# The value product of an attention loop: one matmul of 512 query columns per head and key step in place of two of 256

**Profiler page.** How to read it: one execution, slowest core, us unless ns; L and a number is a source line. 1 busy time by engine, 2 the same in 40 slices (tenths; PEclk the granted TensorE clock), 3 DMA queues, 4 the chain that set the end, 5 groups by cost and what they waited for, 6 DMA issues and landing times.

```text
span 2695.2 us, 53820 instructions
## 1 busy us (share of the span) xinstructions
PE 2386.4 (89%) x19632; PEld 1441.8 (53%) x19632; DVE 2053.6 (76%) x3149; ACT 1720.4 (64%) x2439; POOL 576.5 (21%) x562
## 2 busy tenths in 40 slices
PE   1689998998998998998998999975399999999993
PEld 0333433433433443343343343364399999999993
DVE  3677887886886887787787789266388989988885
ACT  0056666675675676666666677832388888888881
POOL 3011021021021021022022000257322222222222
PEclk6588999998998998998999899976699999999997
DMA  3101001001001001001001010023555555545435
GB/s 126 46 23 41 3 21 41 5 21 40 6 20 36 11 15 39 13 11 40 16 6 43 19 64 2 2 78 140 182 133 134 151 122 142 154 121 136 98 54 140
DMA packets 117494, 167.99 MB, mean 62 GB/s; under 512 B 30160, under 2 KB 89808, under 8 KB 111184
## 3 DMA queue, kind: packets, MB, share of 16 engines
q1 hardware_dynamic: 95440, 136.99, 16.8%
q0 software_dynamic: 21888, 28.72, 5.6%
HBM read 166.16 MB, written 40.87 MB: 77 GB/s over the span
## 4 chain that ended last, share of the span: by engine, by line
PE 70%; SPq 13%; POOL 6%; issue 3%; DMA 3%; DVE 3%; ACT 2%; POOLq 0%; DVEq 0%; ACTq 0%
PE bank L642 16%; PE bank L773 13%; PE wide L792 13%; PE wide L622 12%; SPq L309 10%; PE wide L609 9%; PE bank L680 3%; POOL slots L552 3%; SPq L350 2%; PE bank L670 1%; DMA swapped<-plain 1%; DVE mpart L953 1%; PE wide L758 1%; ACT probs L850 1%; SPq L334 1%
## 5 line engine op out<-in xcount | busy, mean ns | idle before, releaser
L953 DVE TENSOR_REDUCE mpart<-wide 128x2 f32<-128x1024 f32 x1024 | 1243.3, 1224 | 365.4 <-PE wide L609 353.5
L850 ACT ACTIVATE probs<-wide 128x1024 f32<-128x1024 f32 x1024 | 1045.7, 1023 | 500.2 <-PE wide L622 489.9
L642 PE MATMUL bank<-probs,vw 128*20 128x256 f32 x8192 | 665.6, 398 | 4.4 <-ACT part L841 0.6
L622 PE MATMUL wide<-kq 50*128 50x512 f32 x2048 | 528.8, 513 | 79.0 <-DMA kq<-mrow 78.2
L609 PE MATMUL wide<-kq 50*128 50x512 f32 x2048 | 476.4, 462 | 86.0 <-DMA kq<-hl 66.2
L622 PEld LDWEIGHTS wide<-kq 50*128 50x128 f32 x2048 | 196.4, 188 | 463.6 <-issue 265.0
L792 PE MATMUL wide<-x_r,w_r 128*128 128x256 f32 x2880 | 402.3, 286 | 6.3 <-DVE w_r L1122 4.8
L773 PE MATMUL bank<-w_r,h_r 128*128 128x256 f32 x2880 | 384.2, 283 | 1.1 <-DVE free L1170 1.1
L792 PEld LDWEIGHTS wide<-x_r,w_r 128*128 128x128 f32 x2880 | 369.9, 194 | 6.9 <-issue 5.0
L773 PEld LDWEIGHTS bank<-w_r,h_r 128*128 128x128 f32 x2880 | 362.5, 192 | 1.3 <-DVE free L1170 1.3
L908 ACT ACTIVATE free<-wide,bup_sb 128x256 f32<-128x256 f32 x480 | 245.7, 512 | 132.8 <-PE wide L792 130.7
(11 more groups left out here) (145 smaller groups left out, 1396.7 us busy)
## 6 DMA issues: line engine op xcount, KB each, us to landing
v_all<-w_exp SPq DMA_DIRECT2D x120, 1024.0 KB
kq<-hl SPq DMA_DIRECT2D x768, 32.0 KB, 2.0
free<-slots SPq DMA_DIRECT2D x60, 264.0 KB, 3.1
kq<-mrow SPq DMA_DIRECT2D x512, 1.0 KB
bdn_sb<-b_exp SPq DMA_DIRECT2D x60, 128.0 KB, 2.1
swapped<-plain SPq DMA_DIRECT2D x56, 128.0 KB, 2.3
v_all<-x_t SPq DMA_DIRECT2D x8, 512.0 KB, 5.6
v_all<-x SPq DMA_DIRECT2D x4, 1024.0 KB, 10.3
```

The costliest lines, as they stand in the source:

```text
L622: last = nc.tensor.matmul(dst[:, e * QC:(e + 1) * QC], kq[rows, g % 2, 1, pr, kt * P:(kt + 1) * P], kq[rows, g % 2, 0, pr, qc * QC:(qc + 1 ...
L642: last = nc.tensor.matmul(banks[6][32 * h:32 * h + VW, cols], vw[:, g % 2, kt, h, :], probs[:, step % 2, h, cols], start=(kt == 0 and half ...
L850: nc.scalar.activation(probs[:, step % 2, 2 * pr:2 * pr + 2, :], wide[PLACE["P2", slot] % 3][:, :].rearrange("p (e c) -> p e c", e=2), ACT ...
L953: nc.vector.tensor_reduce(mpart[:, pr, :, t, kc], wide[PLACE["P1", n] % 3][:, :].rearrange("p (e c) -> p e c", e=2), X, ALU.max).then_inc( ...
```

**Old kernel.**

| what | value |
|---|---|
| time, median of 3 runs (lowest to highest) | 2703.42 us (2697.49 to 2704.9) |
| profiled execution: its time, its span | 2696.96 us, 2695.2 us |
| TensorE, VectorE, ScalarE busy in the span | 89%, 76%, 64% |
| L953 maximum: count, busy, mean of one | 1024, 1243.3 us, 1224 ns |
| L850 exponential: count, busy, mean of one | 1024, 1045.7 us, 1023 ns |
| L642 value product: instructions, busy | 8192, 665.6 us |
| TensorE, VectorE, ScalarE busy between 1000 and 1200 us | 186.19, 155.04, 133.61 us |
| mean granted TensorE clock, whole span | 0.915 |

**Reference program.**

```python
scores = jnp.einsum('bhqd,bhkd->bhqk', q, k) / np.sqrt(HD).astype(np.float32)
attn = jax.nn.softmax(scores, axis=-1)
out = jnp.einsum('bhqk,bhkd->bhqd', attn, v)
out = out.transpose(0, 2, 1, 3).reshape(b, s, HID)
return out @ wo.T + bo
```

**Modification.** The value product of a step is issued as a whole in the odd slot, over 512 columns, and no longer half in each slot. The semaphore `s_pv` counts steps and no longer halves.

```diff
-            def pv(step, half):
+            def pv(step):
                 g, kt = step // N_STEP, step % TPB
-                if kt == 0 and half == 0:
+                if kt == 0:
...
-                if half == 0:
-                    pe.wait_ge(s_exp, 2 * (step + 1))
-                cols = slice(half * QC // 2, (half + 1) * QC // 2)
+                pe.wait_ge(s_exp, 2 * (step + 1))
                 for h in range(HPG):
 
-                    last = nc.tensor.matmul(banks[6][32 * h:32 * h + VW, cols], vw[:, g % 2, kt, h, :], probs[:, step % 2, h, cols],
-                                            start=(kt == 0 and half == 0), stop=(kt == TPB - 1), tile_position=(0, 32 * h),
+                    last = nc.tensor.matmul(banks[6][32 * h:32 * h + VW, :], vw[:, g % 2, kt, h, :], probs[:, step % 2, h],
+                                            start=(kt == 0), stop=(kt == TPB - 1), tile_position=(0, 32 * h),
                                             skip_group_check=True)
                 last.then_inc(s_pv, 1)
...
-                if slot >= 2:
-                    pv(slot // 2 - 1, slot % 2)
+                if slot >= 2 and slot % 2:
+                    pv(slot // 2 - 1)
                 if slot in MISC:
                     misc(*MISC[slot])
-            for half in range(2):
-                pv(ALL // 2 - 1, half)
+            pv(ALL // 2 - 1)
...
-                act.wait_ge(s_pv, 2 * TPB * (bn + 1))
+                act.wait_ge(s_pv, TPB * (bn + 1))
...
-                        act.wait_ge(s_pv, 2 * (step - 1))
+                        act.wait_ge(s_pv, step - 1)
...
-                    dve.wait_ge(s_pv, SLOTS * (g - 1))
+                    dve.wait_ge(s_pv, N_STEP * (g - 1))
```

**Effect.**

| | before | after |
|---|---|---|
| median time (runs, lowest to highest) | 2703.16 us (4, 2697.49 to 2704.9) | 2781.83 us (4, 2776.68 to 2785.2) |
| span of the profiled execution | 2695.2 us | 2783.4 us |
| TensorE, VectorE, ScalarE busy | 89%, 76%, 64% | 84%, 74%, 60% |
| mean granted TensorE clock | 0.915 | 0.919 |

A forecast was written before the change was run, and what follows sets the result against it. The prediction took a closed loop through TensorE and ScalarE to bound plain steps: about 230 x 0.41 = 94 us, less some 15 for small jobs, 80 us more, giving 2780 us, range 2728 to 2850.

The forecast's parts named there:

- The loop: Plain key step, closed through two engines: the hidden half product moves behind the odd slot's maximum scores, 2.60 to about 3.02 us.
- The price of the whole product: Value product on TensorE: 256 more columns add an estimated 0.41 us, so 0.97 us where two halves took 1.12.
- TensorE saves 0.15 us per step, but stands waiting for the exponential meanwhile.: TensorE in each step: the whole product saves 0.15 us, but the engine waits for the exponential meanwhile.
- Which steps pay: Of 512 steps, about 120 with projections or values, the last 22 and some 140 under SyncE's queue excepted: 230 x 0.41 = 94 us.
- The stalls gave back: Stalls in some 140 steps under SyncE's queue can absorb the delay; were they to absorb more, near 2730 us.
- Less 15 us for the small jobs that now fill the wait: TensorE's new wait for the exponential: small jobs fill it, taking some 15 us off the 94 us.
- the forecast's 80 us for such steps: Net over the plain steps that pay: about 94 us less some 15, so 80 us more.
- Steps with projections and values gain slightly: About 120 of 512 steps carry projections or values in each slot; TensorE is the limit there, and they gain slightly.
- The end without maximum scores stays: The last 22 steps have no maximum scores, so they were left out of the steps that pay.
- The way to the other side: Rival: loop not so tight, TensorE's work decides; 0.15 us in 500 steps brings 75 us, 2630 us; faster 0.07.
- A lower granted clock in the new waits: Case: the granted clock falls in the new waits, and the time ends above 2850 us; no chance of its own.

**Why the prediction was right.**

The forecast was 2780 us, with 2728 to 2850 as its range and 85% for slower; 2781.83 us was measured, 79 us over the kernel before. The main cause: the value product stands in a closed loop through TensorE and ScalarE, scores, exponential, maximum scores of the next slot (which need the bank that the exponential frees), product, next scores. With half the product per slot the loop took 2.60 us per step and hid the other half beside the exponential; with the whole product in the odd slot it takes 3.03 us.

- **The loop: a step without projections or values goes from 2.60 to 3.02 us.** Right: the trace shows 1.62 + 0.43 + 0.99 = 3.04 us, and the median of such steps is 3.03. A copy that delayed the exponential inside the loop by 0.21 us made the changed kernel 44 us slower, and the same copy ahead of the other exponential 3 us.
- **The price of the whole product, 0.97 us against 1.12 for two halves.** The number is right, 0.98 to 0.99 us; its working is loose. The rows it was read from, 0.35 us for 256 columns and 0.16 for 64, give 0.96 ns per column and pass, that is 0.49 us for the added columns. The forecast put 0.41, about 0.8 ns, which no row gave; that 0.43 was measured (0.99 less 0.56) is partly luck. What saves the 0.13 us is the single block, not the 512 columns: both halves of 256 columns in the odd slot also took 0.99 us, and that kernel 2787.97 us, within 0.3% of the changed one.
- **"TensorE saves 0.15 us per step, but stands waiting for the exponential meanwhile."** Right, at 0.13 us: the product was busy for 98.7 us less, and the maximum scores waited 186.0 us for the exponential where it had been 10.6.
- **Which steps pay: 230 of 512, 94 us.** The sum is close, the count is where this step missed. It took some 140 steps, those beside SyncE's queue, to stay as they were. In the trace the median of all 364 steps without projections or values rises by 0.42 us, 152 us together; but what these steps have above their median falls from 157 us to 98 (the wait for the row of maxima alone from 78.2 to 50.4 us), which leaves 94 us. The stalls gave back, as the forecast said they could; it was not that steps stayed as they were.
- **Less 15 us for the small jobs that now fill the wait.** The mechanism and the size show: the 30 steps with the transposes of the output go from a median of 3.11 to 3.04 us while their neighbours go from 2.61 to 3.03, which gives back 13 us, and the 61 with the transposes of the maxima give 1. These steps lie among the 364, though, so what they gave is already in the 94 us, and the forecast's 80 us for such steps was 14 too few.
- **Steps with projections and values gain slightly, as TensorE is the limit there.** A miss, small: +1.3 and -1.9 us in sum, so nothing. A copy ahead of the even exponential lengthened these steps by 0.20 us too, so in the changed kernel the loop through ScalarE holds them as well.
- **The end without maximum scores stays.** A miss: its 21 whole steps went from 46.6 to 39.3 us.
- **The way to the other side: TensorE's work decides, and 2630 us.** It did not come: TensorE was busy 84% of the span instead of 89%, and the kernel was slower. The attempt to fill its wait, the product ahead of the maximum scores, came to 2821.48 us, since the product then stood in the loop through VectorE (reduction, bank, next scores), at 3.25 us a step.
- **A lower granted clock in the new waits, above 2850 us.** It did not come either: the mean granted clock was 0.919 of full speed, against 0.915 before.

The errors in the single terms nearly cancel, which is why the time came out 2 us from the forecast, closer than its terms deserve.

**What to carry to other kernels.**

In a pipeline over a ring of buffers, follow one buffer from its writer to its reader and back to the next writer, and add up what the in-order engine has to pass on the way: work inside that loop lengthens each turn by its whole length, less what stalls elsewhere give back, and work beside it costs nothing until the next loop closes. Merging two small pieces saved 0.13 us of engine time per step here and made the step 0.42 us longer, because both pieces then lay in the loop; two halves in two slots were the better balance. Idle time in front of an instruction isn't a place for more work until the loops through the other engines have been added up as well.

**What the runs showed of the hardware.**

In the trace each f32 matmul of the product is two instructions. A block of eight such instructions of 256 columns, the half product of four heads, takes 0.56 us alone, sixteen in one block take 0.99 us, and eight of 512 columns 0.98 to 0.99 us: halving the columns of each instruction cost almost nothing, opening a second block 0.13 us.

Two exponentials one behind the other take 1.94 us, though each lasts 1.02, an overlap of 0.10 us; the copy of 0.31 us likewise delayed the exponential behind it by 0.21. The Trainium skill, "ScalarE: Activation LUTs", What ACT_TABLE_LOAD costs, puts the overlap of back-to-back activations at about 93 ns. These traces agree. At the end of attention, where no maximum scores are left, the exponentials follow more closely after than before. In the kernel before:

```profile
1739.65 0.63 PE L642 MATMUL bank<-probs,vw 128*20 128x256 f32 x8
1739.76 2.01 ACT L850 ACTIVATE probs<-wide 128x1024 f32<-128x1024 f32 x2 [0.17 <-PE wide L622]
...
1740.21 0.50 PE L622 MATMUL wide<-kq 50*128 50x512 f32 x2
1740.84 0.14 PEld L642 LDWEIGHTS bank<-probs,vw 128*20 128x20 f32 x8 [0.45 <-ACT probs L850]
1740.84 0.63 PE L642 MATMUL bank<-probs,vw 128*20 128x256 f32 x8
...
1741.40 0.50 PE L622 MATMUL wide<-kq 50*128 50x512 f32 x2
```

And in the changed kernel:

```profile
1816.85 0.73 PE L622 MATMUL wide<-kq 50*128 50x512 f32 x4
...
1817.39 8.36 ACT L847 ACTIVATE probs<-wide 128x1024 f32<-128x1024 f32 x9 [0.34 <-PE wide L622]
```

Before, a gap of 0.17 us stands behind every pair of exponentials, and the two of a pair, at 2.01 us, overlap by only 0.03; after, the nine exponentials of the window shown run without a gap at 8.36 / 9 = 0.93 us each. A step there fell from 2.18 to 1.83 us, which is how the end got shorter. The traces suggest why: before, half a product stands between the even scores (1740.21) and the odd ones (1741.40) and waits for the last odd exponential; after, the scores of both slots run as one block of four ahead of the product. No run changed this alone.
